# Query tiles grouped by half instead of by parity, with a reordered prologue and tail, in a transformer block with relative attention

## The edit

Three things change. A bank of exponents holds the low or the high four query tiles, so that the diagonal of the keys cuts at most one of the two halves in a slot; the rows of the output bank and the copies out of it follow. In the prologue the second sequence's residual, norm and projections move ahead of most far score tiles and out of the slots of lead, and the splits, stores and loads that hang on them move too. In the tail VectorE leaves the last two hidden units of the first sequence, and their total, to places after the last slot, and TensorE widens that sequence after the other's bottleneck.

```diff
-FAR_FIRST, FAR_NEXT = 6, 9
+FAR_FIRST = 3
+IN_SLOTS = len(DVE_ORDER[2]) - 2
...
 def queries_of(kt, t):
-    return (t // 2 + (kt + 1) % 2) % 2, t % 2
+    return (t // 2 + int(kt >= QT // 2)) % 2, t % 2
...
             def exponents(n, t):
...
-                odd, g = queries_of(kt, t)
+                half, g = queries_of(kt, t)
...
                 for i in range(4):
-                    qt = 2 * i + odd
+                    qt = 4 * half + i
                     if abs(qt - kt) <= 1:
...
-                cut = len(range(odd, kt, 2))
+                cut = min(max(kt - 4 * half, 0), 4)
                 for variant, a, b in ((1, 0, cut), (0, cut, 4)):
                     if a < b:
...
-                                        queries[:, :, a:b, odd, g, :], start=first, stop=True,
+                                        queries[:, :, 4 * half + a:4 * half + b, g, :], start=first, stop=True,
...
         @block.tensor: prologue, then tail
             for j in range(8):
                 qe(j)
-            pe.wait_ge(g_ready, 2)
-            for i in range(FAR_FIRST):
-                far(i)
             widen(1)
-            for i in range(FAR_FIRST, FAR_NEXT):
+            for i in range(3):
                 far(i)
-            for j in range(8, Q_FIRST):
-                qe(j)
-            for i in range(FAR_NEXT, len(FAR)):
-                far(i)
             transposes(3)
+            [qe 8 to 15, far tiles 3 to 15 and project_q(1), project_k(1) in turns]
...
             for c in range(2):
                 project_out(c, 2 + c, proj_in_psum)
-            widen(2)
             transposes(5)
             bottleneck(3)
+            widen(2)
             hidden_sum(3, range(PE_UNITS[3]))
...
         @block.vector: prologue, slots, tail
+            residual(1, x1_of[1])
+            moments(3, x1_of[1])
             for sc, t in FAR[:FAR_FIRST]:
                 score_max(sc, t)
-            residual(1, x1_of[1])
-            moments(3, x1_of[1])
-            for sc, t in FAR[FAR_FIRST:FAR_NEXT]:
-                score_max(sc, t)
             normalised(3, x1_of[1])
-            for sc, t in FAR[FAR_NEXT:]:
-                score_max(sc, t)
             xn_t_copy(3)
+            for sc, t in FAR[FAR_FIRST:]:
+                score_max(sc, t)
...
                 if n == RELU_SLOT:
-                    hidden_sum(2)
-                if n == SLOTS:
-                    g_total(2)
+                    hidden_sum(2, range(IN_SLOTS))
...
+            hidden_sum(2, [IN_SLOTS])
             dve.wait_ge(at_in_psum, 2)
             [copy of the transposed attention rows]
+            hidden_sum(2, [IN_SLOTS + 1])
             for c in range(2):
                 dve.wait_ge(proj_in_psum, c + 1)
                 add_attention(1, c, 2 + c, x2_ready)
-            layer_norm(5, x1_of[1])
+            moments(5, x1_of[1])
+            g_total(2)
+            normalised(5, x1_of[1])
             xn_t_copy(5)
+            hidden_sum(3)
             residual(2, xn[0])
-            hidden_sum(3)
             g_total(3)
...
         @block.scalar: scale_q(1), shift_k(1) and cut(0) from slots -9, -6 and -3 to ahead of
         slot -11; cut(1) from slot -1 to slot -3; xn_t_copy(3) from after 16 staged tiles to after 8
         @block.gpsimd: rests_of_parts() from after max_rests(0) to ahead of fix(1, 0);
         last_parts() from after fix(2, 0), fix(2, 1) to ahead of clear_rest(2, 0)
         @block.sync: the stores of the second sequence's first split parts ahead of the stores of
         unit 2's bias products; max_rows(0) ahead of load_k(1, 0), load_k(1, 1) and load_q(4)
         max_to_rows(0) of TensorE and the copy behind it from slot -2 to slot -3
```

More of the change, by code:

```diff
@@ L111, in parted_in @@
         return UNITS - 1
-    return (n + 2) // QT if t == 0 and (n + 2) % QT == 0 and 0 <= n + 2 < SLOTS - QT else None
+    if t == 2 and n + 3 == 0:
+        return 0
+    return (n + 2) // QT if t == 0 and (n + 2) % QT == 0 and 0 < n + 2 < SLOTS - QT else None
 def rings():
@@ L569, in _, with store_part @@
             load_skewed(1, 1)
[L570 to L583, removed]
+            def store_part(i):
                 sp.wait_ge(*((q_cut_by_act, i + 1) if i < 2 else (q_rest_by_pool, 2)))
@@ L587, in _ @@
                 store_k(1, i)
+            store_part(0)
+            for quarter in range(4):
+                store_qe(2, quarter)
+            max_rows(0)
+            load_k(1, 0)
+            load_k(1, 1)
+            load_q(4)
+            sp.wait_ge(x_new, 4)
+            load_skewed(2, 0)
+            store_part(1)
+            store_qe(3, 0)
+            store_part(2)
             sp.wait_ge(v_in_psum, 2)
             load_skewed(2, 1)
+            store_qe(3, 1)
             for v in range(UNITS):
@@ L736, in _ @@
                 clear_rest(1, half)
+            rests_of_parts()
             for quarter in range(2):
@@ L741, in _ @@
             max_rests(0)
-            rests_of_parts()
             for quarter in range(2, 4):
                 fix(1, quarter)
+            keep_last(3, 0)
+            last_parts()
             pool.wait_ge(x_new, 4)
             clear_rest(2, 0)
-            for quarter in range(2):
-                fix(2, quarter)
-            last_parts()
             pool.wait_ge(q_rest_by_pool, 2)
@@ L752, in _ @@
             clear_rest(2, 1)
-            keep_last(3, 0)
+            for quarter in range(2):
+                fix(2, quarter)
             for v in range(UNITS):
@@ L887, in attention_rows @@
                 act.wait_ge(t_filled, number + 1)
-                dst = at_t[:].rearrange("p (t o e q) -> p o e t q", t=4, o=2, e=2)[:, c]
+                dst = at_t[:, c * BANK:(c + 1) * BANK].rearrange("p (t e q) -> p e t q", t=4, e=2)
                 act.copy(dst, ps[:, from_bank, :].rearrange("p (e t q) -> p e t q", e=2, t=4)).then_inc(t_freed, 1)
@@ L897, in slot @@
                     attention_rows(n - AT_SLOT)
[L898 to L901, removed]
                 if n == -3:
-                    cut(0)
-                if n == -1:
                     cut(1)
@@ L915, in slot @@
                     xn_t_copy(4)
-            for j in range(Q_FIRST):
+            for j in range(8):
                 stage_qe(j)
             xn_t_copy(3)
+            for j in range(8, Q_FIRST):
+                stage_qe(j)
+            scale_q(1)
+            shift_k(1)
+            cut(0)
             for n in range(-S_LEAD, SLOTS + 2):
@@ L922, in _ @@
             act.wait_ge(at_in_psum, 1)
-            dst = at_t[:].rearrange("p (t o e q) -> p o e t q", t=4, o=2, e=2)[:, 0]
+            dst = at_t[:, 0:BANK].rearrange("p (t e q) -> p e t q", t=4, e=2)
             act.copy(dst, ps[:, 0, :].rearrange("p (e t q) -> p e t q", e=2, t=4)).then_inc(at_by_act, 1)
@@ L972, in xn_t_copy, with hidden_sum @@
                 dve.tensor_copy(xn_t[b][:, BANK:T], ps[:, NORM_BANKS[r][1], :]).then_inc(xnt_by_dve, 1)
-            def hidden_sum(r):
+            def hidden_sum(r, some=None):
                 b = r % B
                 dve.wait_ge(s_by_act, r + 1)
-                for i, j in enumerate(DVE_ORDER[r]):
+                for i in some or range(len(DVE_ORDER[r])):
+                    j = DVE_ORDER[r][i]
                     n = dve_units_before(r) + i
@@ L1146, in slot @@
                     unit_max((n + S_LEAD) // QT)
-                if n == -S_LEAD + 8:
+                if n == -S_LEAD + 2:
                     place_v(1)
@@ L1154, in slot @@
                 if n == RELU_SLOT:
-                    hidden_sum(2)
-                if n == SLOTS:
-                    g_total(2)
+                    hidden_sum(2, range(IN_SLOTS))
+            residual(1, x1_of[1])
+            moments(3, x1_of[1])
             for sc, t in FAR[:FAR_FIRST]:
                 score_max(sc, t)
-            residual(1, x1_of[1])
-            moments(3, x1_of[1])
-            for sc, t in FAR[FAR_FIRST:FAR_NEXT]:
+            normalised(3, x1_of[1])
+            xn_t_copy(3)
+            for sc, t in FAR[FAR_FIRST:]:
                 score_max(sc, t)
-            normalised(3, x1_of[1])
-            for sc, t in FAR[FAR_NEXT:]:
-                score_max(sc, t)
-            xn_t_copy(3)
             for n in range(-S_LEAD, SLOTS + 2):
                 slot(n)
+            hidden_sum(2, [IN_SLOTS])
             dve.wait_ge(at_in_psum, 2)
-            dst = at_t[:].rearrange("p (t o e q) -> p o e t q", t=4, o=2, e=2)[:, 1]
+            dst = at_t[:, BANK:T].rearrange("p (t e q) -> p e t q", t=4, e=2)
             dve.tensor_copy(dst, ps[:, 1, :].rearrange("p (e t q) -> p e t q", e=2, t=4)).then_inc(at_by_dve, 1)
+            hidden_sum(2, [IN_SLOTS + 1])
             for c in range(2):
@@ L1252, in second_batch @@
             def second_batch(n, t):
[L1254 to L1261, removed]
+                if t == 1 and n + S_LEAD in (0, 1):
+                    first = 4 * (n + S_LEAD)
                     project_v(1, range(first, first + 4))
```

(38 more changed lines are left out.)

## The program it belongs to

```python
x = x + 0.5 * ffn(layernorm(x));  x = x + attn(layernorm(x));  x = x + 0.5 * ffn(layernorm(x))

def ffn(x):                                   # M = 64, INNER = 16
    s = einsum('btd,dm->btm', x, Win) + bin_
    h = relu(s[..., None] * W1 + b1)
    g = einsum('btmh,mh->btm', h, W2) + b2
    return einsum('btm,md->btd', g, Wout) + bout

def attn(x):                                  # H = 16, G = 4, hd = 8, B = 2, T = 1024
    q, k, v = heads of x @ Wq.T, x @ Wk.T, x @ Wv.T      # k and v repeated 4 times
    scores = einsum('bhqd,bhkd->bhqk', q * (1 / hd) ** 0.5, k)
    dist = clip(pos[None, :] - pos[:, None], -127, 127) + 127
    scores = scores + einsum('bhqd,kqd->bhqk', q, E[dist])
    p = softmax(scores)
    return einsum('bhqk,bhkd->bhqd', p, v) as rows @ Wo.T
```

## Where the time went without the edit

| what | value |
|---|---|
| median of the runs | 510.26 us |
| the profiled execution's own time | 509.54 us |
| its span | 507.8 us |
| TensorE matmul, busy | 456.8 us (90%) |
| VectorE, busy | 437.5 us (86%) |
| ScalarE, busy | 387.3 us (76%) |
| GpSimd, busy | 210.4 us (41%) |

### Its profile

One profiled execution on the slowest core, in us unless ns is written; L12 is line 12 of the kernel. 1 busy time (PEld: TensorE's weight loads), 2 busy tenths in 40 slices (PEclk: granted clock), 3 DMA queues, 4 the chain that ended last, 5 costly groups with the idle time before them and its releaser, 6 DMA issues.

```text
span 507.8 us, 12793 instructions
## 1 busy us (share of the span) xinstructions
PE 456.8 (90%) x4656; PEld 235.1 (46%) x4656; DVE 437.5 (86%) x1123; ACT 387.3 (76%) x731; POOL 210.4 (41%) x435
## 2 busy tenths in 40 slices
PE   1987377989999999999999999999999999997675
PEld 1443032334555555555555555555555555442632
DVE  4889598688999999999999999999998899757564
ACT  1874330478999999999999999999998677896052
POOL 6930237378634435454353634435454330400030
PEclk9999555759999999999999999999999999999558
DMA  4005899876979897987989789798886800000011
GB/s 131 1 0 167 246 336 326 284 255 220 365 234 277 261 340 223 285 266 232 309 254 334 241 240 319 227 298 274 277 260 189 281 3 1 4 2 1 0 41 43
DMA packets 82071, 102.18 MB, mean 201 GB/s; under 512 B 4884, under 2 KB 77916, under 8 KB 82008
## 3 DMA queue, kind: packets, MB, share of 16 engines
q1 hardware_dynamic: 81216, 100.86, 63.7%
q10 hardware_dynamic: 792, 0.50, 0.3%
HBM read 61.52 MB, written 39.44 MB: 199 GB/s over the span
## 4 chain that ended last, share of the span: by engine, by line
PE 72%; DVE 13%; DMA 6%; issue 3%; ACT 2%; POOL 2%; DVEq 0%; SPq 0%; ACTq 0%; POOLq 0%
PE ps L1354 23%; PE ps L1340 13%; PE ps L1331 10%; PE ps L1314 10%; PE ps L1290 5%; DVE bias L1000 2%; PE ps L1216 2%; DVE bias L962 2%; DMA k<-k_rows 2%; PE ps L1371 2%; DMA qe_dram<-qe_stage 2%; DVE norms L943 2%; PE ps L1192 2%; DVE far_max L1090 1%; ACT probs L875 1%
## 5 line engine op out<-in xcount | busy, mean ns | idle before, releaser
L875 ACT ACTIVATE probs<-ps 128x512 f32<-128x512 f32 x512 | 267.2, 620 | 12.7 <-PE ps L1340 12.4
L1314 PE MATMUL ps<-k,q 48*128 48x512 bf16 (+3 forms) x704 | 180.9, 336 | 8.7 <-DVE far_max L1090 5.1
L1087 DVE CUSTOM_DVE_ANT_0 score_copy<-ps,bias 128x512 bf16<-128x512 f32 x256 | 166.9, 688 | 19.4 <-PE ps L1314 16.1
L1090 DVE TENSOR_REDUCE far_max<-ps 128x1 f32<-128x512 f32 x256 | 165.2, 683 | 6.3 <-PE ps L1314 6.3
L1340 PE MATMUL ps<-q,k 51*128 51x384 bf16 (+3 forms) x896 | 155.1, 287 | 0.0
L1331 PE MATMUL ps<-ident,bias 64*128 64x64 f32 x1408 | 145.1, 229 | 2.3 <-DMA q<-max_row 1.2
L1331 PEld LDWEIGHTS ps<-ident,bias 64*128 64x128 f32 x1408 | 125.1, 139 | 29.7 <-ACT probs L875 9.9
L1354 PE MATMUL ps<-probs,v_all 128*32 128x512 f32 x1024 | 137.2, 608 | 1.4 <-ACT probs L875 1.4
L868 ACT COPY qe_stage<-ps 128x512 f32<-128x512 f32 x128 | 74.4, 591 | 39.3 <-PE ps L1290 34.1
L1314 PEld LDWEIGHTS ps<-k,q 48*128 48x128 bf16 x704 | 56.0, 95 | 37.7 <-DVE far_max L1090 20.0
L1340 PEld LDWEIGHTS ps<-q,k 51*128 51x128 bf16 x896 | 69.9, 98 | 0.0
(11 more groups left out here) (102 smaller groups left out, 374.7 us busy)
## 6 DMA issues: line engine op xcount, KB each, us to landing
bias<-qe_dram SPq DMA_DIRECT2D x64, 768.0 KB, 7.5
qe_dram<-qe_stage SPq DMA_DIRECT2D x64, 512.0 KB, 8.8
q<-q_rows SPq DMA_DIRECT2D x32, 192.0 KB, 7.5
k<-k_rows SPq DMA_DIRECT2D x28, 102.0 KB
bias<-in_x SPq DMA_DIRECT2D x2, 512.0 KB, 5.7
out<-bias SPq DMA_DIRECT2D x4, 256.0 KB, 2.5
q_rows<-bias SPq DMA_DIRECT2D x1, 768.0 KB, 3.6
q_rows<-late_rows SPq DMA_DIRECT2D x1, 768.0 KB, 8.7
```

The source lines that it names most:

```text
L875: act.activation(probs[:, 4 * (n % 2) + t, :], ps[:, from_bank, :], ACT.Exp).then_inc(t_freed, 1)
L1087: dve.tensor_tensor_reduce(score_copy[:, t, :], ps[:, from_bank, :], bias[:, s, h, qt, :], 1.0, -3.0e38, ALU.add, ALU.max, near_max[:, par ...
L1090: dve.tensor_reduce(far_max[:, par, tile:tile + 1], ps[:, from_bank, :], AX_X, ALU.max).then_inc(s_freed, 1)
L1314: yield pe.matmul(out, q_set[rows, s, h, P * qt:P * qt + P], keys, start=True, stop=True)
```

## Timing with the edit

The edit saved 2.7% of the run time.

The changed kernel takes 497.6 us, the median of 4 runs (493.38 to 498.86), against 509.79 us; the ratio is 0.973, with a 95% interval from 0.968 to 0.977. Its profiled execution took 496.51 us, with a span of 494.7 us.

A forecast was written before the change was run, and what follows sets the result against it. TensorE was taken to pace the 128 slots, with VectorE's floor allowing 13 us of gain. From 510.3 us, 7 for the slots, 5 for the prologue and 4 for the tail gave 494 us, range 486 to 505.

The forecast's parts named there:

- Tail: Behind the last slot: two hidden units of 1.9 us and a 0.75 us total leave the last attention output's way; 4 us.
- Prologue: Ahead of the slots: second sequence's residual and moments fill VectorE's idle time, GpSimd's split remainders come earlier; 5 us.
- The other reason: In the prologue: the second sequence's split remainders, 4.21 us of GpSimd on the chain, come earlier; within the 5 us.
- Slots: In the 128 key-tile slots: TensorE sets the pace, and 704 instead of 896 key-query matmuls save 7 us.
- The way to the other side: First two banks hold up to six bias transposes; ScalarE waits 0.2 us more per slot, giving 526 us; slower 0.07.

## Review

### Why the prediction was right, and where it was not

The kernel became 12.2 us faster, 497.6 us for 509.8; the forecast was 494, within 486 to 505. Three parts of the change bring this about, each shown by putting it back alone. The reference for them is a variant of the changed kernel with as many key-query calls as before, which keeps its pace and took 493.47 us in its one run, without the fall of the clock that is told below. From the kernel before to that variant the traces lose 16.1 us: 7.1 behind the last product with the values (the tail), 4.9 ahead of the first (the prologue), and 4.1 between them, in the slots. The main cause is thus the new order of work behind and ahead of the slots, VectorE's above all; the new banks give the least.

- **Tail, the largest part in the traces.** With the old tail alone the kernel took 499.22 us, 5.8 more than the reference, and the stretch behind the last product with the values is 42.4 us before, 35.7 after. The forecast was 4 us: two hidden units of 1.9 us and a total of 0.75 us no longer stand ahead of the last attention output. That mechanism was right, and it gave 4.2 us (TensorE idled there for 5.04 us, now 0.83). The term was too small because it put the clock at nothing. Behind the long idle time TensorE was granted half of it, behind the short one all: the transposes and the projection behind it take 1.94 and 3.75 us at a granted 0.50 with the old tail, and 1.06 and 2.02 at 1.00 with the new, another 2.6 us.
- **Prologue.** The forecast was 5 us. With the old prologue alone the kernel took 500.15 us, 6.7 more than the reference; of that its trace has 4.3 ahead of the first product with the values and 1.4 in the tail, for which no reason is shown (tails of kernels with the same order lie between 35.3 and 36.8 us). From the end of the first sequence's split to the first product it takes 63.5 us with the old order and 58.6 with the new. The size was right, and so was the reason that the second sequence's residual would fill VectorE's idle time: it begins at 62.0 us in the reference, 67.65 before, where it stood behind far score maxima for which VectorE had idled 4.85 us. The other reason, that the remainders on GpSimd come earlier, holds as far as it goes: they moved by 15 us but did not leave the chain, on which they stand from 89.77 us for 4.20 us, ahead of the first row maxima. What also shrank, and was not in the forecast, was VectorE's normalising of the second sequence, 8 operations that took 4.87 us while GpSimd corrected biases and take 2.13 us now that they come before it.
- **Slots.** The forecast was 7 us, since TensorE was taken to set the pace and the new banks need 192 calls fewer. This is the step that failed. The slots gave 3.8 us, and neither reason holds. With the calls split up again to 896 the unit of eight slots stayed at 21.45 us. Without the 1,408 bias transposes six slots of eight stayed within 0.03 us, an ordinary one at 2.55, and the unit lost only 0.14. VectorE sets the pace there, with ScalarE close behind, in the kernel before too: its ordinary slots also take 2.55 us. The gain is the order inside one slot of eight, in which the previous unit's outputs are turned: 3.52 us before, 3.26 after, of 0.29 us that a unit gains as a whole. VectorE's wait for TensorE's scores behind that slot fell from 0.47 to 0.21 us, and it has no other in a unit. With the old banks alone the unit went back to 21.72 us and the kernel took 497.49, 4.0 more than the reference.

The error came from reading TensorE's busy row, 100.00 us of 100, as work. With a third of its instructions taken away the row still said 98.95. The Trainium skill, Perfetto Trace Analysis, section Identifying the Most-Contended Engine, says that matmul busy time is no good measure of how close TensorE is to its limit, and names weight-load time as one to take, beside the share of the peak arithmetic; for VectorE and ScalarE occupancy will do. These traces agree as far as they go: weight loads filled 54.23 us of 100 before, 51.75 after and 33.73 without the transposes, while VectorE stood at 96.22, 97.54 and 98.00. But weight loads alone do not tell when TensorE does set the pace: with the half without the diagonal first, where VectorE waits for it 25 times in 32 slots, they filled 51.13 us of 92.93, 55%, hardly more than before.

- **The way to the other side** was that more transposes in one bank could hold the slots up through ScalarE's waits, for 526 us. In the changed kernel they did not: ScalarE waits 1.9 us for TensorE over four units, 3.5 before. The danger is real, and the order decides: with the half without the diagonal first, the unit takes 23.23 us and the kernel 520.4, slower than before. There VectorE waits for TensorE's scores, 7.8 us over four units for 0.8, and the heavy banks come third, where no scores run beside them.

Last, the three parts add up to 16.5 us (5.8 + 6.7 + 4.0), as forecast 16, yet 12.2 were measured. That the sum of the forecast comes out is luck in its terms: about 3 us too many for the slots stand against 3 too few for the tail. Some 3 to 4 us went to a fall of TensorE's clock that nobody forecast: in both traces of the changed kernel it is granted 0.50 from about 30 to 36 us, the first split ends at 53.0 us instead of 50.0, and the first product comes at 111.6 us, where the variant that keeps the clock has it at 109.3. One run of the changed kernel took 493.4 us at the mean clock of that variant. Why the fall comes is not known.

### What to carry to other kernels

Read the pace of a loop from the distances of one of its operations, slot by slot, before and after: two lists of starts show whether all slots or only one changed, and a busy share near 100% of TensorE does not. Where VectorE sets the pace of a slot, as here, what counted on TensorE was which work stands behind which (21.44 or 23.23 us a unit for two orders), not how many calls there are (21.44 and 21.45 with 704 and 896). A wait taken out ahead of TensorE may be worth more than its length: here 4.2 us of wait brought another 2.6, because the matmuls behind it kept their clock.

### What the hardware showed beside

- Kernels with the same program up to 30 us and the same idle time of TensorE there (1.86 us in both traces of the changed kernel, 1.89 without the bias, 1.86 with the old tail) were granted different clocks behind it: 0.50 for about 6 us in the changed kernel, 1.00 over the same stretch in the other two. Ahead of it the changed kernel's traces have twenty wide matmuls in groups with idle times of 0.15 us between them, the other two in one row; whether that matters no run shows. With widening and hidden sums at 0.50, the first split's end moved by 3 us.
- VectorE's normalising, first in the kernel before, then in the changed one:

```profile
73.50 4.87 DVE L962 TENSOR_SCALAR bias<-x,norms 128x128 f32<-128x128 f32 x8
```

```profile
70.42 2.13 DVE L967 TENSOR_SCALAR bias<-x,norms 128x128 f32<-128x128 f32 x8
```

In the first, GpSimd works on biases from 73.41 us on, in the second it is idle. The Trainium skill, SBUF — State Buffer, section SBUF: two separate sides, says that VectorE and GpSimd share one pair of ports, and that a GpSimd instruction and one of VectorE that uses the pair (in a two-port mode, for instance) lock each other out for the whole instruction. The trace agrees with it, 4.87 us against 2.13, and with the old prologue alone they took 4.87 us again. But no trace shows the mode of these instructions, and no run here took GpSimd's work away by itself, so the cause is argued, not shown.
